# Two norms done in parts inside the stages that feed them, row sums kept along the way, and the four-head attention's masks made by GpSimd

## The diff under test

The mask of the four-head attention is made by GpSimd, in its own queue. `gat_norm_stage` is gone: a `RowNorm` does its work inside the stage ahead, for the first 8 (propagation) or 9 (attention) tiles while the last ones are still being computed, and then for the last 3 or 2; its shift is added to x ahead of time by GpSimd. Operations that write the last value of x also give out its row sums (`accum_out`), and the next layernorm uses these in place of its own sum.

```diff
@@ layernorm_stage
-                chain.link(nc.vector.reduce_sum(total[:], core.x[:], AX.X))
-                nc.vector.tensor_scalar(neg_mean[:], total[:], -1.0 / P, None, ALU.mult).then_inc(mean_ready, 1)
+                if have_totals:
+                    summed = core.totals
+                else:
+                    summed = total
+                    chain.link(nc.vector.reduce_sum(total[:], core.x[:], AX.X))
+                nc.vector.tensor_scalar(neg_mean[:], summed[:], -1.0 / P, None, ALU.mult).then_inc(mean_ready, 1)
@@ ffn_stage and deep_ffn_stage
-                                scalar=comb[:, t, e:e + 1], in1=core.x[:, t, :], op0=ALU.mult, op1=ALU.add)
+                                scalar=comb[:, t, e:e + 1], in1=core.x[:, t, :], op0=ALU.mult, op1=ALU.add,
+                                accum_out=core.totals[:, t:t + 1] if e == experts - 1 else None)
@@ row_attention
+        def make_mask(pool, t):
+            pool.wait_ge(adj_in[t % 2], 16 * (t // 2 + 1))
+            if t >= 2:
+                pool.wait_ge(maxed, heads * (t - 1))
+            nc.gpsimd.tensor_scalar(mask[:, t % 2, :], links[:, t % 2, :], 0.0, MASKED, ALU.is_le,
+                                    ALU.mult).then_inc(mask_made, 1)
...
+                    for t in range(2):
+                        make_mask(pool, t)
+                    norm.move(pool)
+                    for t in range(2, T):
+                        make_mask(pool, t)
@@ row_attention, ScalarE
                         if k % heads == 0:
                             spread_inv(k // heads - 1)
+                            if k == len(items):
+                                norm.root(act, 1, 0, T - 2)
...
+                if norm is not None:
+                    norm.root(act, 2, T - 2, T)
@@ row_attention, VectorE
-                                if all_masks is None and t + 2 < T:
-                                    make_mask(t + 2)
...
                             invert(k // heads - 1)
+                            if k == len(items) - heads:
+                                norm.take(dve)
+                                dve.wait_ge(taken, T - 2)
+                                norm.centre(0, T - 2)
+                            if k == len(items):
+                                norm.gained(dve, 1, 0, T - 2)
+                                norm.invert(dve, 1, 0, T - 2)
                         if k >= heads and k % heads == 2:
                             scale(k // heads - 1)
+                            if k == len(items) - heads + 2:
+                                norm.square(0, T - 2)
...
+                if norm is not None:
+                    norm.finish(dve, 0, T - 2)
+                    dve.wait_ge(taken, T)
+                    norm.centre(T - 2, T)
+                    norm.square(T - 2, T)
+                    norm.gained(dve, 2, T - 2, T)
+                    norm.invert(dve, 2, T - 2, T)
+                    norm.finish(dve, T - 2, T)
@@ propagation_layer, last block (early = T - 3)
+                        if t == T - 1:
+                            norm.take(dve)
+                            dve.wait_ge(taken, early)
+                            norm.centre(0, early)
+                        if t == T:
+                            norm.square(0, early)
+                        if t == T + 1:
+                            norm.gained(dve, 1, 0, early)
+                            norm.invert(dve, 1, 0, early)
+                            norm.finish(dve, 0, early)
+                    dve.wait_ge(taken, T)
+                    norm.centre(early, T)
...
-        gat_norm_stage(core, "g0n", z, h["g0_gain"], h["g0_shift"])
@@ RowNorm (new)
+    def move(self, pool):
...
+        self.nc.gpsimd.tensor_tensor(x[:], x[:], over_tiles(self.shift[:]), ALU.add).then_inc(self.moved, 1)
...
+    def finish(self, dve, a, b):
+        dve.wait_ge(self.moved, 1)
+        for t in range(a, b):
+            self.chain.mark(self.nc.vector.scalar_tensor_tensor(
+                out=self.core.x[:, t, :], in0=self.centred[:, t, :], scalar=self.rstd[:, t:t + 1], in1=self.core.x[:, t, :],
+                op0=ALU.mult, op1=ALU.add, accum_out=self.core.totals[:, t:t + 1]))
```

More of the change, by code:

```diff
@@ L44, in __init__ @@
         self.ident = sb("ident", [P, P])
+        self.totals = sb("totals", [P, T])
+        self.have_totals = False
     def sem(self, name):
@@ L133, in layernorm_stage @@
     nc = core.nc
+    have_totals, core.have_totals = core.have_totals, False
     by_dve = 5
@@ L493, in _ @@
                         router.add_biases(dve, e - 1)
+    core.have_totals = True
 class LinkMasks:
@@ L820, in _, with row_attention @@
                         nc.vector.tensor_tensor(out[:, a:b, 0:P], y, rep, ALU.add).then_inc(node_kept, 1)
-def row_attention(core, h, layer, out, all_masks=None):
+def row_attention(core, h, layer, out, all_masks=None, norm=None):
     nc = core.nc
@@ L905, in _ @@
             def _(sp):
+                if norm is not None:
+                    norm.load(sp)
                 for t in range(2, T if all_masks is None else 2):
@@ L908, in _ @@
                     load_links(sp, t)
+            if norm is not None:
+                @block.gpsimd
+                def _(pool):
+                    for t in range(2):
[3 more added lines that the diff above has]
+                        make_mask(pool, t)
             @block.tensor
@@ L1051, in _ @@
                 nc.vector.memset(probs[:, :, N:NP], 0.0).then_inc(cleared, 1)
[L1053 to L1058, removed]
                 def biggest(k):
@@ L1108, in scale @@
                                             ALU.mult).then_inc(scaled_made, 1)
[L1110 to L1113, removed]
+                if all_masks is not None:
                     nc.vector.tensor_scalar(core.x[:], core.x[:], 0.5, None, ALU.add).then_inc(half_added, 1)
@@ L1144, in finish @@
                     nc.vector.scalar_tensor_tensor(out=core.x[:, t, :], in0=out[:, t, :], scalar=0.5, in1=core.x[:, t, :],
-                                                   op0=ALU.mult, op1=ALU.add).then_inc(summed, 1)
+                                                   op0=ALU.mult, op1=ALU.add,
+                                                   accum_out=core.totals[:, t:t + 1]).then_inc(summed, 1)
                 for k in range(len(items) + (3 if columns else 6)):
@@ L1205, in gat_layer @@
         out = ctx.enter_context(nc.sbuf_tensor(f"g{layer}_out", [P, T, P], F32))
-        row_attention(core, h, layer, out, all_masks)
-        if layer == 1:
-            gat_norm_stage(core, "g1n", out[:], h["g1_gain"], h["g1_shift"])
+        norm = RowNorm(core, ctx, "g1n", out, h["g1_gain"], h["g1_shift"]) if layer == 1 else None
+        row_attention(core, h, layer, out, all_masks, norm)
 class TurnUnits:
@@ L1499, in _ @@
                         dve.wait_ge(x_added, t + 1)
-                        nc.vector.tensor_tensor(core.x[:, t, :], core.x[:, t, :],
-                                                turned_probs[:, (heads * t + 6) % turned_slots, extra, :],
-                                                ALU.add).then_inc(x_added, 1)
+                        nc.vector.scalar_tensor_tensor(out=core.x[:, t, :], in0=core.x[:, t, :], scalar=1.0,
+                                                       in1=turned_probs[:, (heads * t + 6) % turned_slots, extra, :],
+                                                       op0=ALU.mult, op1=ALU.add,
+                                                       accum_out=core.totals[:, t:t + 1]).then_inc(x_added, 1)
                     if p % 2 == 0 and p // 2 + 1 < T:
@@ L1718, in _, with __init__, sb, load @@
                                             negate=True).then_inc(negated, 1)
+class RowNorm:
+    def __init__(self, core, ctx, name, out, gain, shift):
+        self.core, self.nc, self.out = core, core.nc, out
+        def sb(n, shape):
+            return ctx.enter_context(core.nc.sbuf_tensor(f"{name}_{n}", shape, F32))
+        self.gain, self.shift = sb("gain", [P, P]), sb("shift", [P, P])
+        self.centred, self.squares = sb("centred", [P, T, P]), sb("squares", [P, T, P])
+        self.total, self.neg_mean, self.sums, self.var, self.deviation, self.rstd, self.t1 = [
+            sb(n, [P, T]) for n in ("total", "neg_mean", "sums", "var", "deviation", "rstd", "t1")]
+        self.steps, self.loaded, self.moved, self.var_made, self.root_made = core.sems(
+            *[f"{name}_{s}" for s in ("steps", "loaded", "moved", "var_made", "root_made")])
+        self.loads = [(self.gain[:], gain.partition_broadcast(P)), (self.shift[:], shift.partition_broadcast(P))]
+    def load(self, sp):
+        for dst, src in self.loads:
+            sp.dma_start(dst, src).then_inc(self.loaded, 16)
+    def move(self, pool):
+        x = self.core.x
+        pool.wait_ge(self.loaded, 16 * len(self.loads))
```

(54 more changed lines are left out.)

## The program it belongs to

```python
def _L1_gnn_ref(x, adj, W, a, gamma, beta):          # the four-head attention
    h = (x @ W).reshape(n, heads, head_dim)
    e = src[:, :, None] + dst.T[None, :, :]
    e = jnp.where(e > 0, e, ALPHA * e)
    e = jnp.where(adj[:, None, :] > 0, e, NEG_INF)   # the mask
    attn = jax.nn.softmax(e, axis=-1)
    out = jnp.einsum('nhm,mhd->nhd', attn, h).reshape(n, heads * head_dim)
    mu, var = jnp.mean(out, -1, keepdims=True), jnp.var(out, -1, keepdims=True)
    return (out - mu) / jnp.sqrt(var + LN_EPS) * gamma + beta

x = x + _L0_gnn_ref(_layernorm(x, axis=-1), adj, ...)   # ends in the same kind of norm
x = x + _L0_ffn_ref(_layernorm(x, axis=-1)[None], ...)[0]
x = x + _L1_gnn_ref(_layernorm(x, axis=-1), adj, ...)
x = x + _L1_ffn_ref(_layernorm(x, axis=-1)[None], ...)[0]
...                                                     # two more pairs, each behind a _layernorm
```

## Baseline

| | |
|---|---|
| three runs | 1206.19, 1211.07, 1215.32 us (median 1211.07) |
| the profiled execution: its time, its span | 1215.54, 1213.7 us |
| VectorE busy | 834.1 us (69% of the span), 1965 instructions |
| TensorE busy | 939.7 us (77%) |
| ScalarE busy | 598.6 us (49%) |
| GpSimd busy | 58.3 us (5%), 62 instructions |
| in both attentions of this form: exponential, mean of 55 | 1421 ns |
| copy of the turned tile, mean of 55 | 1333 ns |
| VectorE's two passes, mean of 55 | 1558 and 1626 ns |
| mask of a tile, mean of 11 | 888 ns |

### One profiled run, no edit

One profiled execution on the slowest core, in us unless ns is written; L12 is line 12 of the kernel. 1 busy time (PEld: TensorE's weight loads), 2 busy tenths in 40 slices (PEclk: granted clock), 3 DMA queues, 4 the chain that ended last, 5 costly groups with the idle time before them and its releaser, 6 DMA issues. The chain is left out here.

```text
span 1213.7 us, 19309 instructions
## 1 busy us (share of the span) xinstructions
PE 939.7 (77%) x7249; PEld 706.6 (58%) x7249; DVE 834.1 (69%) x1965; ACT 598.6 (49%) x1035; POOL 58.3 (5%) x62
## 2 busy tenths in 40 slices
PE   6578777648894987667664978889988999978991
PEld 2237735647892755555552557857755666654890
DVE  3787258789867676999947578743357777756552
ACT  3523347750232444788872536554335666651450
POOL 0000000000000000000000000000000000000773
PEclk8899878769996997999996988989988999997995
DMA  1000003426001011111002510020031110005123
GB/s 29 1 0 2 5 1 107 140 72 201 15 1 40 1 55 48 49 49 49 26 1 73 191 48 1 2 71 1 1 109 48 49 49 25 2 2 172 48 52 97
DMA packets 32060, 58.65 MB, mean 48 GB/s; under 512 B 7759, under 2 KB 21566, under 8 KB 31966
## 3 DMA queue, kind: packets, MB, share of 16 engines
q1 hardware_dynamic: 28706, 52.91, 13.2%
q0 software_dynamic: 1856, 3.80, 1.4%
q10 hardware_dynamic: 1404, 0.69, 0.2%
HBM read 54.08 MB, written 3.31 MB: 47 GB/s over the span
## 5 line engine op out<-in xcount | busy, mean ns | idle before, releaser
L63 PE MATMUL psum<-x,ident 128*128 128x512 f32 x160 | 89.5, 721 | 59.3 <-PEq L57 48.0
L939 PE MATMUL psum<-ident,g_probs 128*128 128x128 f32 x605 | 85.5, 295 | 56.5 <-ACT g_probs L1029 49.9
L939 PEld LDWEIGHTS psum<-ident,g_probs 128*128 128x128 f32 x605 | 72.8, 152 | 66.1 <-ACT g_probs L1029 56.1
L63 PEld LDWEIGHTS psum<-x,ident 128*128 128x128 f32 x160 | 36.1, 233 | 104.0 <-issue 104.0
L1067 DVE CUSTOM_DVE_ANT_0 g_masked<-g_dst,g_mask 128x1354 f32<-128x1354 f32 x55 | 85.7, 1558 | 10.3 <-ACT g_dst L996 10.3
L487 DVE SCALAR_TENSOR_TENSOR x<-psum,comb,x 128x128 f32<-128x128 f32 x176 | 48.3, 343 | 60.9 <-PE psum L438 60.9
L1073 DVE SCALAR_TENSOR_TENSOR g_masked<-g_dst,g_neg_src,g_masked 128x1354 f32<-128x1354 f32 x55 | 89.4, 1626 | 1.1
L1029 ACT ACTIVATE g_probs<-g_masked,g_neg_max 128x1354 f32<-128x1354 f32 x55 | 78.1, 1421 | 14.6 <-DVE g_masked L1073 12.3
L2335 POOL DMA_INDIRECT f_xs<-f_n_rows,f_gather_row x29 | 29.2, 1007 | 1131.5 <-DVE f_gather_row L2516 1123.0
L761 ACT ACTIVATE g_turned_probs<-psum 128x512 f32<-128x512 f32 (+2 forms) x90 | 48.5, 586 | 61.1 <-PE psum L1371 55.0
L1371 PE MATMUL psum<-ident,g_probs 128*128 128x128 f32 x484 | 71.3, 286 | 7.1 <-ACT g_turned_probs L761 6.2
(11 more groups left out here) (470 smaller groups left out, 1962.3 us busy)
## 6 DMA issues: line engine op xcount, KB each, us to landing
g_adj_t<-in_adj_t SPq DMA_DIRECT2D x22, 704.0 KB, 4.1
g_links<-in_adj SPq DMA_DIRECT2D x22, 704.0 KB, 4.1
t_links<-in_adj SPq DMA_DIRECT2D x11, 704.0 KB, 6.1
f_stock<-in_f_w SPq DMA_DIRECT2D x16, 256.0 KB, 5.2
f_w1s<-in_f_w SPq DMA_DIRECT2D x8, 128.0 KB, 2.4
f_w2s<-in_f_w SPq DMA_DIRECT2D x8, 128.0 KB, 2.8
f_n_rows<-n SPq DMA_DIRECT2D x1, 704.0 KB, 8.4
x<-in_x SPq DMA_DIRECT2D x1, 640.0 KB
```

The costliest lines, as they stand in the source:

```text
L63: self.nc.tensor.matmul(self.ps[:, bank, :], self.ident[:], self.x[:, 0:4, :].rearrange("p t c -> p (t c)"), start=True, stop=True)
L939: mm = nc.tensor.transpose(core.ps[:, 3 * (k % 2) + j // 4, (j % 4) * P:(j % 4 + 1) * P], probs[:, k % probs_slots, j * P:(j + 1) * P], co ...
```

## Timing with the edit

Slower: a run takes 1.2% more time than it did.

| | before | after |
|---|---|---|
| median of four runs | 1208.63 us (1205.44 to 1215.32) | 1223.48 us (1220.45 to 1226.78) |
| ratio of after to before | | 1.0116, 95% interval 1.0061 to 1.0172 |
| the profiled execution: its time, its span | 1215.54, 1213.7 us | 1220.45, 1218.6 us |

The kernel became slower by 1.2%.

The account below looks back on a forecast made before the run. The prediction took VectorE to bound the kernel where the change acts. Masks 4, norms 15 and layernorm sums 3, less 2 for accumulator reads, made 20 us won: 1191 us, range 1182 to 1204.

Parts of the forecast that it names:

- the term for the masks: Four-head attention: GpSimd makes the masks with no wait expected; 4 us counted as won, of 7.6 us at most.
- The way to the other side: Four-head attention: GpSimd's masks hold VectorE some 2.7 us per tile, tile 16 us, 1211 us; within 1% 0.20, slower 0.04.
- What VectorE gains without the mask: Four-head attention: VectorE needs about 13.25 us per tile in place of 14.15; over nine masks 7.6 us at most.
- The norms in parts: Tails of propagation layer and attention: most tiles centred and squared while VectorE waits for TensorE; 7.5 us won each, 15 in all.
- the finishing of the first tiles: Both norms, after the last tile: 0.34 plus a 0.08 accumulator read for each of 8 or 9 tiles, about 3.5 us.
- The kept row sums: Seven layernorms lose their 1.62 us sum, partly hidden by ScalarE's table load and TensorE; about 0.4 us each, 3 won.
- accumulator reads: After the last expert's additions: reads of 0.08 us each cost 2 us back.

## Review

### Why the prediction was wrong

**The main cause.** The kernel is slower because VectorE stands still for 3.74 of the 4.95 us in which GpSimd runs one operation over 1408 columns. In each tile of the four-head attention a VectorE addition of 128x4 elements, which takes 0.16 us, took 3.90 while the mask was being made, and the tile grew from 14.15 to 17.08 us. Nine tiles that lose 2.93 us each make 26.4; the masks alone, put into the kernel before, made it 29.5 us slower (1242.79 against 1213.25, ratio 1.0251, interval 1.0191 to 1.0310). It is not a wait for the mask: the same operation on tiles that nobody else uses, put into the kernel before, stretched the same addition to the same 3.90 us. And it hangs on the single long operation: with each mask made in two operations of 704 columns, the changed kernel took 1196.27 us against 1215.67 of the kernel before, and its tile 14.26 us in place of 17.08.

**The step that failed.** It is the term for the masks, which took GpSimd's work to run beside VectorE's at little cost. The prediction said that GpSimd has a whole tile of time for each mask, that no wait for it is to be expected, and counted 4 us won, since no row showed what GpSimd's computing costs VectorE. The first half held: VectorE waited for a mask only once, for the first one (4.97 us), and none came late in the steady part. The term was set at 4 us won and measured as 26 to 33 lost. The gap in the evidence was named and then filled with a mild guess. VectorE's own rows held the warning: in the kernel before it was busy for 118 of 120 us there, so that anything that holds it goes into the tile in full.

**The way to the other side was seen and held unlikely.** The prediction priced it: a loss of some 2.7 us of VectorE's time per tile would make a tile of 16 us and eat up what the norms win. VectorE lost 3.74 us per tile, the mask's 0.81 came off, and the tile took 17.08. An outcome faster by over 1% was given 0.76, and one slower by over 1%, which came, 0.04. One page that bears on it is this: the Trainium skill, "GPSIMD Engine Reference", section "8. Key points", says that GpSimd shares its SBUF interfaces with VectorE, with contention for VectorE instructions that have two SBUF inputs or run in a two-port mode. This case's traces agree as far as they go: the addition that stretched reads two tensors from SBUF, and 85 additions that read one from PSUM took 22.35 us beside GpSimd and 22.37 without it. The page gives no size for it, and not all of GpSimd's time counts: VectorE's next pass, which reads two tensors from SBUF, took its usual 1.62 us from 543.06 on, though GpSimd's mask ran to 543.92.

**What VectorE gains without the mask** was about right: 17.08 less the 3.74 of the standstill is 13.34 us a tile, and 13.25 was forecast. Over nine masks that makes 7.3 us (nine times 0.81), against the 7.6 that were put as the most.

**The norms in parts** were right and a little undersized. 7.5 us were forecast to be won at each, with 8.5 left after the last tile; the tail of the attention went from 15.34 to 5.85 us and that of the propagation layer from 16.4 to 7.85, 18 us in all. Part of what was undersized is the finishing of the first tiles: 0.42 us were counted for each, an operation of 0.34 and an accumulator read of 0.08, but one tile followed another in 0.27, since the next operation starts as the read starts (in the propagation layer at 364.15, 364.42 and 364.70). With the masks made by VectorE again, the changed kernel took 1190.22 us (ratio to before 0.9813, interval 0.9760 to 0.9867), close to the 1191 forecast for the whole. That is luck: the 1191 counted 4 us for masks on GpSimd, and without that term the others came out at 23 us where 16 were counted. Of the 23 the traces show 18 in the two tails and 1.8 in the layernorms. Another 3.1 lies in the opening of the four-head attention, 23.37 us before and 20.31 in this kernel, in which TensorE was granted a mean clock of 0.72 and of 0.84 of full speed, mixtures of its levels of 1.2 and 2.4 GHz; whether that belongs to the change is not shown.

**The kept row sums** were counted at 3 us won and 2 lost in accumulator reads. Behind the attention's norm they gave nothing: from the layernorm's block start to the end of its transposes it is 8.90 us before (653.72 to 662.62) and 9.01 after (663.03 to 672.04), since the transposes wait for six idle products of TensorE, which took 7.15 and 7.81 us. Over all seven layernorms, each from VectorE's first operation to the end of its copy out of PSUM, it is 68.8 us before and 67.0 after, 1.8 won; single ones lie between 0.8 lost and 1.1 won. The accumulator reads cost next to nothing where the trace was read: the last 22 additions of the first experts' layer, half of them with a read, took 5.91 us in place of 5.78, because the reads lie beside the next addition.

**Why the loss is not larger than 1.2%.** The norms' gain and the masks' loss stand in the same change: about 23 won, and some 30 lost: 29.5 by the masks put alone into the kernel before, 33 by the distance from 1190.22 with VectorE's masks to 1223.48 with GpSimd's, which were not measured side by side.

### What to carry to other kernels

An engine that computes in another's shadow is only free if the two can run at the same time, and a trace in which they never have doesn't show that. Before work is moved to GpSimd beside a busy VectorE, put an operation of that form and length on two spare tiles and see whether VectorE's own operations stretch; here additions that read one tensor from PSUM didn't, and several operations that read two from SBUF did. If the work must go there, try it in shorter pieces: here two operations of 704 columns held VectorE for 0.94 us, and one of 1408 for 3.74. That took the loss away and won nothing over leaving the masks on VectorE (a tile of 14.26 us against 14.15). And a busy share doesn't show such a loss: look for a short operation with a long duration.

### What the runs showed of the hardware that was not expected

- The same mask of 1408 float32 columns took VectorE 0.89 us and GpSimd 4.95; 704 columns took GpSimd 2.56. The Trainium skill, "GPSIMD Engine Reference", section "4.1 Engine selection", calls GpSimd "roughly line-rate" for operations with one input; this one, with two arithmetic steps on its one tensor, took 5.6 times as long as on VectorE, and the measurement decides.
- The loss isn't in proportion to GpSimd's time: 3.74 us beside one operation of 4.95 us, 0.55 beside one of 2.56. It ends before GpSimd's operation does, 0.97 us before the end of the long one (542.95 against 543.92) and 1.78 before that of the short one (557.03 against 558.81). Why is left open.
- The waiting goes both ways. Where GpSimd's first mask in the steady part was issued during a VectorE pass of 1.62 us, it took 6.18 us in place of 4.95, and with the masks in halves the second piece, issued during a pass of 1.56 us, took 3.78 in place of 2.56.
- In the timeline after, GpSimd's addition of the shift held VectorE as well, in the propagation layer: the pass of 1354 columns beside it took 4.53 us, where its neighbours took 1.62. It reads the same tensor as both of its inputs, though the row names it once.

```profile
199.90 1.62 DVE L1881 SCALAR_TENSOR_TENSOR g_below<-g_probs,g0p_middle 128x1354 f32<-128x1354 f32 x1
200.87 3.68 POOL L1754 TENSOR_TENSOR x<-x,g0n_shift 128x1408 f32<-128x1408 f32 x1 [200.45 <-DMA g0n_shift<-in_g_shift]
...
201.45 4.53 DVE L1881 SCALAR_TENSOR_TENSOR g_below<-g_probs,g0p_middle 128x1354 f32<-128x1354 f32 x1
```
